# A four-layer graph network: three tiles a lap copied in layers 0 to 2, none in layer 3, whose identity products become transposes

**Trace summary.** The page is one execution under the profiler, slowest core; times in us unless marked ns, Lnnn a source line. Parts: engine busy times, 40 slices in busy tenths (PEclk is TensorE's granted clock), DMA queues, the critical chain, the costliest instruction groups (busy, mean ns, idle before and its releaser), DMA issues.

```text
span 8855.8 us, 164932 instructions
## 1 busy us (share of the span) xinstructions
PE 5592.6 (63%) x25938; PEld 4442.9 (50%) x25938; DVE 2253.4 (25%) x6702; ACT 4139.9 (47%) x28115; POOL 6293.4 (71%) x6565
## 2 busy tenths in 40 slices
PE   6777777777333333333333333333599999999999
PEld 5666666666233333333223333323477777777666
DVE  2222222224222222222111111111423222223333
ACT  4555555555354444444444444444445343335454
POOL 7777777775777777777677777777567555556776
PEclk9999999999999999999999999999957555558787
DMA  3222222221233333333111111111234332224343
GB/s 84 53 53 54 54 53 54 53 53 57 78 80 81 81 80 81 81 81 81 44 41 40 40 40 40 40 40 40 70 99 112 85 86 81 82 82 110 103 113 95
DMA packets 477338, 614.65 MB, mean 69 GB/s; under 512 B 210328, under 2 KB 332953, under 8 KB 476441
## 3 DMA queue, kind: packets, MB, share of 16 engines
q0 software_dynamic: 206336, 317.34, 15.2%
q1 hardware_dynamic: 270193, 286.46, 10.9%
q10 hardware_dynamic: 112, 4.92, 0.2%
HBM read 583.57 MB, written 24.58 MB: 69 GB/s over the span
## 4 chain that ended last, share of the span: by engine, by line
POOL 52%; PE 23%; issue 19%; DMA 2%; ACT 1%; DVE 1%; POOLq 1%; ACTq 1%; DVEq 0%; SPq 0%
POOL gat L519 52%; PE ps L596 6%; PE ps L688 6%; PE ps L686 5%; PE ps L589 4%; ACT cols L836 1%; DMA gat<-tab_h,idx 1%; ACTq L831 0%; PE ps L749 0%; PE ps L621 0%; PE ps L614 0%; POOLq L533 0%; DMA drow<-in_dst_cols 0%; PE ps L615 0%; DVE st L1002 0%
## 5 line engine op out<-in xcount | busy, mean ns | idle before, releaser
L589 PE MATMUL ps<-hot,msg 128*96 128x64 f32 x9984 | 1744.1, 350 | 1277.7 <-DVE msg L1128 993.3
L589 PEld LDWEIGHTS ps<-hot,msg 128*96 128x96 f32 x9984 | 1594.0, 259 | 1484.5 <-issue 1123.4
L519 POOL DMA_INDIRECT gat<-tab_a,idx x1612 | 1549.2, 961 | 860.6 <-issue 436.9
L836 ACT ACTIVATE cols<-nodes_b 96x1 f32 x13312 | 1650.9, 194 | 776.3 <-issue 718.2
L836 ACT ACTIVATE cols<-nodes_a 96x1 f32 x13312 | 1665.6, 194 | 710.7 <-issue 698.7
L519 POOL DMA_INDIRECT gat<-tab_h,idx x1612 | 1600.5, 993 | 501.4 <-issue 482.4
L519 POOL DMA_INDIRECT gat<-in_x,idx x1612 | 1552.5, 963 | 508.7 <-issue 490.3
L519 POOL DMA_INDIRECT gat<-tab_x,idx x1612 | 1526.3, 947 | 514.3 <-issue 490.3
L589 PE MATMUL ps<-hot,gat 128*96 128x64 f32 x3328 | 634.7, 372 | 1158.6 <-DMA gat<-tab_x,idx 1156.2
L589 PEld LDWEIGHTS ps<-hot,gat 128*96 128x96 f32 x3328 | 568.8, 275 | 1252.7 <-issue 1126.8
L596 PE MATMUL ps<-w,attr 33*128 33x96 f32 x3328 | 840.0, 431 | 52.8 <-issue 52.8
(11 more groups left out here) (115 smaller groups left out, 3011.7 us busy)
## 6 DMA issues: line engine op xcount, KB each, us to landing
attr<-in_attr SPq DMA_DIRECT2D x832, 192.0 KB
drow<-in_dst_rows SPq DMA_DIRECT2D x416, 128.0 KB
attr<-in_attr0T SPq DMA_DIRECT2D x416, 64.0 KB
gat<-in_x,idx POOLq DMA_INDIRECT x1612
gat<-tab_h,idx POOLq DMA_INDIRECT x1612
gat<-tab_x,idx POOLq DMA_INDIRECT x1612
gat<-tab_a,idx POOLq DMA_INDIRECT x1612
bwin<-tab_b SPq DMA_DIRECT2D x416, 24.0 KB
```

Of the source, the lines that this page charges most:

```text
L519: pool.indirect_dma_start(out=gat[:, to, j * D:(j + 1) * D], out_offset=None, in_=table, in_offset=bass.IndirectOffsetOnAxis(ap=idx[:, ind ...
L589: mm = pe.matmul(ps[b][0:D, 0:WIN], lhs[:, j * D:(j + 1) * D], hot[:, g.slot(4), j * WIN:(j + 1) * WIN], start=(j == 0), stop=(j == J - 1))
L836: ins = act.activation(cols[0:D, column(place):column(place) + 1], XT[l][:, bass.ds(node, 1)], ACT.Identity)
```

**Old kernel.**

| what | value |
| --- | --- |
| the profiled execution's own time | 8857.71 us |
| its span in the trace | 8855.8 us |
| GpSimd (POOL) busy | 6293.4 us, 71% |
| TensorE (PE) busy | 5592.6 us, 63% |
| ScalarE (ACT) busy | 4139.9 us, 47% |
| VectorE (DVE) busy | 2253.4 us, 25% |
| granted TensorE clock, mean of the span | 0.907 |
| the same, 6800 to 8700 us (layer 3) | 0.65 |
| TensorE busy, 6800 to 8700 us | 1838.09 of 1900 us |
| TensorE busy, 2350 to 4100 us (layer 1) | 655.36 of 1750 us |
| VectorE busy, 2350 to 4100 us (layer 1) | 493.83 of 1750 us |

**Computes.**

```python
# layer 0
msg = relu(x[src] + edge_attr_32 @ We + be);  aggr = segment_sum(msg, dst)
h = x + aggr; h = relu(h @ W1 + b1) @ W2 + b2; batch norm; relu
# layer 1
h = gelu(x @ W_pre + b_pre);  msg = h[src] * edge_attr_96;  aggr = segment_sum(msg, dst)
# layer 2
pooled = segment_sum(x[src], dst) + (1 + eps) * x;  ...
# layer 3
e = concatenate([h[src], h[dst]]); e = relu(e @ Wm1 + bm1) @ Wm2 + bm2
m = segment_sum(e * edge_attr_96, dst)
h_new = relu(concatenate([h, m]) @ Wu1 + bu1) @ Wu2 + bu2
# after each layer: x = layernorm(x + layer(x))
```

**Patch.**

`COPIED` goes from 2 to 3, for layers 0 to 2 only: in the last group of a lap three tiles are copied and one is gathered. ScalarE keeps 64 quads (256 columns), VectorE copies the other 32 quads (128 columns). Both engines read the next quad's numbers before they copy the present one. Layer 3 copies nothing and gathers all tiles; its identity products are marked as transposes. The window's first nodes are read four groups at a time. The load of x^T waits for the two `dst` lists, and the first fill of `AGG` is split 2/5 to ScalarE and 3/5 to VectorE instead of half and half.

```diff
-COPIED = 2
+COPIED = 3
...
-        def copied(g):
-            return g.slot(LAP) == LAP - 1
+        def copied(g, l):
+            return l < 3 and g.slot(LAP) == LAP - 1
...
-                return lap_value(g, l, 16 * J)
+                return lap_value(g, l, 16 * J) if l < 3 else g.uses(SLOTS).value(16 * J, 16 * J * (3 * LAPS + 1))
...
-                        if g.slot(LAP) == 4 and g.within(G):
+                        if l < 3 and g.slot(LAP) == 4 and g.within(G):
                             load_list(l, g)
...
-                        if l == 3 and g.within(G) and copied(g):
...
-                        elif l == 3 and g.within(G):
+                        if l == 3 and g.within(G):
...
                                 mm = pe.matmul(ps[4 + b][0:D, j * P:(j + 1) * P],
                                                gat[:, g.slot(SLOTS), j * D:(j + 1) * D], ident[:, :],
-                                               start=False, stop=(j == J - 1))
+                                               start=False, stop=(j == J - 1), is_transpose=True)
...
         def _(act):
+            act.wait_ge(dst_loaded, 32)
             act.dma_start(nodes_a[:, 0:NP], a["xT"]).then_inc(x_loaded, 16)
...
-                for quad in edges_copied(position, 0, ACT_QUADS):
+                def node_numbers(quad):
                     _, nodes = nc.values_load_multi_w_load_instructions(...)
+                    return nodes
+                mine = edges_copied(position, 0, ACT_QUADS)
+                following = node_numbers(mine[0]) if mine else None
+                for quad, after in zip(mine, mine[1:] + [None]):
+                    nodes, following = following, node_numbers(after) if after else None
                     for place, node in zip(quad, nodes):
                         ins = act.activation(cols[0:D, column(place):column(place) + 1],
                                              XT[l][:, bass.ds(node, 1)], ACT.Identity)
...
-                        at = slice(piece * (NP // 4), (piece + 1) * (NP // 4))
+                        at = slice(piece * (NP // 5), (piece + 1) * (NP // 5))
...
-                        if g.within(G):
+                        if l < 3 and g.within(G):
                             copy_columns(l, g)
...
+                mine = edges_copied(position, ACT_QUADS, QUADS)
+                following = node_numbers(mine[0]) if mine else None
+                for quad, after in zip(mine, mine[1:] + [None]):
+                    nodes, following = following, node_numbers(after) if after else None
                     for place, node in zip(quad, nodes):
                         ins = dve.tensor_copy(cols[0:D, column(place):column(place) + 1],
                                               XT[l][:, bass.ds(node, 1)])
...
             def add_window(l, g):
-                first = dve.value_load(first_i[0:1, bass.ds(g.value(), 1)], min_val=0, max_val=N)
+                if g.slot(QUAD) == 0:
+                    _, firsts[:] = nc.values_load_multi_w_load_instructions(
+                        first_i[0:1, bass.ds(g.value(), QUAD)], engines=(mybir.EngineType.DVE,), ...)
+                first = firsts[g.slot(QUAD)]
                 dve.wait_ge(seg_done, g.value(1, l * G + 1))
...
-                        if ACT_QUADS < QUADS and s.within(G):
+                        if ACT_QUADS < QUADS and l < 3 and s.within(G):
                             copy_columns(l, s)
```

More of the change, by code:

```diff
@@ L335, in slot_value, with gat_slot @@
             return g.uses(SLOTS).value(per, per * (layers * (G // SLOTS) + 1))
-        def copied(g):
-            return g.slot(LAP) == LAP - 1
-        def gat_slot(g):
-            return SLOTS if copied(g) else g.slot(SLOTS)
+        def copied(g, l):
+            return l < 3 and g.slot(LAP) == LAP - 1
+        def gat_slot(g, l):
+            return SLOTS if copied(g, l) else g.slot(SLOTS)
         def lap_value(g, l, per=1, plus=1):
@@ L348, in gathered_value @@
         def gathered_value(g, l):
-            if copied(g):
+            if copied(g, l):
                 return lap_value(g, l, 16 * (J - COPIED))
             if g.slot(SLOTS) == SLOTS - 1:
-                return lap_value(g, l, 16 * J)
+                return lap_value(g, l, 16 * J) if l < 3 else g.uses(SLOTS).value(16 * J, 16 * J * (3 * LAPS + 1))
             return slot_value(g, l, 16 * J)
@@ L524, in gather_group @@
             def gather_group(l, table, g, early=False):
-                q = gat_slot(g)
-                if copied(g) and COPIED == J:
+                q = gat_slot(g, l)
+                if copied(g, l) and COPIED == J:
                     return
@@ L534, in gather_group @@
                 pool.nop(nofuse=True)
-                gather(table, q, g.slot(LAP), gathered[q], COPIED if copied(g) else 0)
+                gather(table, q, g.slot(LAP), gathered[q], COPIED if copied(g, l) else 0)
             for g in range(SLOTS):
@@ L663, in _ @@
                         g = s.back(1)
-                        if l == 3 and g.within(G) and copied(g):
[L665 to L679, removed]
-                                                   start=False, stop=(j == J - 1))
-                            mm.then_inc(pre_ready, 1)
-                        elif l == 3 and g.within(G):
+                        if l == 3 and g.within(G):
                             b, rs = g.slot(2), g.slot(ROWSLOTS)
@@ L699, in _ @@
                             if l == 2:
-                                q = gat_slot(g)
-                                if not copied(g) or COPIED < J:
+                                q = gat_slot(g, l)
+                                if not copied(g, l) or COPIED < J:
                                     pe.wait_ge(gathered[q], gathered_value(g, l))
-                                if copied(g):
+                                if copied(g, l):
                                     pe.wait_ge(rows_made, lap_value(g, l))
@@ L871, in _ @@
                             mlp_chunk(l, c, stage)
-                        if g.within(G):
+                        if l < 3 and g.within(G):
                             copy_columns(l, g)
-                            if l < 3 and g.slot(LAP) == COPY_STEPS:
+                            if g.slot(LAP) == COPY_STEPS:
                                 write_rows(l, g)
@@ L969, in copy_columns, with node_numbers @@
                     dve.nop(nofuse=True)
-                for quad in edges_copied(position, ACT_QUADS, QUADS):
+                def node_numbers(quad):
                     _, nodes = nc.values_load_multi_w_load_instructions(
@@ L986, in build_hot @@
                                   ALU.is_equal).then_inc(hot_ready, 1)
+            firsts = [None] * QUAD
             def add_window(l, g):
-                first = dve.value_load(first_i[0:1, bass.ds(g.value(), 1)], min_val=0, max_val=N)
+                if g.slot(QUAD) == 0:
+                    _, firsts[:] = nc.values_load_multi_w_load_instructions(
+                        first_i[0:1, bass.ds(g.value(), QUAD)], engines=(mybir.EngineType.DVE,),
+                        min_val=0, max_val=N,
+                        skip_runtime_bounds_check_because="the least of a group's dst, which are 0 to N")
+                first = firsts[g.slot(QUAD)]
                 dve.wait_ge(seg_done, g.value(1, l * G + 1))
@@ L1105, in _ @@
                 if l < 3:
-                    for piece in range(2, 4):
-                        at = slice(piece * (NP // 4), (piece + 1) * (NP // 4))
+                    for piece in range(2, 5):
+                        at = slice(piece * (NP // 5), (piece + 1) * (NP // 5))
                         ins = dve.tensor_scalar(AGG[l][:, at], XT[l][:, at], 1.0 if l < 2 else bnv[:, 7:8], None,
@@ L1116, in _ @@
                             build_hot(l, s)
-                            to = gat_slot(s)
-                            if l < 2 and (not copied(s) or COPIED < J):
+                            to = gat_slot(s, l)
+                            if l < 2 and (not copied(s, l) or COPIED < J):
                                 dve.wait_ge(gathered[to], gathered_value(s, l))
-                            if l < 2 and copied(s):
+                            if l < 2 and copied(s, l):
                                 dve.wait_ge(rows_made, lap_value(s, l))
```

**Predicted.** GpSimd's gathers were taken to bound layers 0 to 2 and, after the change, layer 3; the profiled 8,857 us less 100, 297 and 8 us became 8,452, plus 30 us for stretched gathers: 8,480 us, between 8,390 and 8,630.

**Outcome.** Change in run time: +1.1%.

The changed kernel takes 8898.42 us (median of five runs, 8897.23 to 8914.9), against 8847.55 us before (five runs, 8753.49 to 9106.2). The ratio is 1.0111 with a 95% interval of 1.0059 to 1.0164: within 2% of before and slightly slower, where 8,390 to 8,630 us was forecast, 4 to 7% under the 9018.33 us known then. The ratio compares fast runs alone, and the two longest runs of before, 9018.33 and 9106.2 us, count as slow. The changed kernel's runs lie within 18 us of each other; those of before spread over 350 us.

The account below looks back on a forecast made before the run.

Parts of the forecast that it names:

- Layers 0 to 2 are bound by the gathers, and 26 fewer a layer give 100 us: Layers 0 to 2: GpSimd's gather issue sets the pace; 26 fewer gathers each at 3.85 us save 100 us, all on the path.
- 30 us for gathers that stretch beside VectorE's new copies: Whole kernel: 30 us added to the forecast of 8,452 us for gathers slowed beside VectorE's new copies.
- VectorE has room for 128 copies a lap: Layers 0 to 2: VectorE's 2.5 quads a step take 3.2 us beside 1.3 of its own, 4.5 of 5 us, fitting narrowly.
- The strongest way to a slower kernel: Layers 0 to 2: VectorE copies of 0.4 us delay gathers, losing over 1,000 us, near 9,600 us; chance of slower 0.05.
- Earlier `dst` lists give 8 us: Start of the kernel: loading the dst lists earlier saves perhaps 8 us.
- The transposes take 0.8 us off a group of TensorE: Layer 3: eight identity records a group, 207 ns each, become four of 175 ns, taking some 0.8 us off 5.97.
- A group at "about 5.15 at the same clock, and less if idle time lets the clock rise": Layer 3: TensorE's group falls from 5.97 to about 5.15 us at granted clock 0.65, less if idle time raises the clock.
- Layer 3 at the gathers' pace is 2,113 us: Layer 3 becomes bound by gathers at 5.08 us a group: 1,664 gathers at 1.27 us, 2,113 us, 297 less.
- The slower runs of before should fall to the same place: Whole kernel: slower runs of before reach the same time as the others, if TensorE's clock no longer sets layer 3.
- Layer 3 without copies: Layer 3: it gains 52 gathers, giving 1,664 at 1.27 us each.

**Why the prediction was wrong.**

The main cause: with transposes for identity products, TensorE's clock stays at 1.2 GHz through all of layer 3. Before, the granted clock there went back and forth between 1.2 and 2.4 GHz, with a mean of 0.63 from 6700 to 8300 us; after, it was 0.50 from the layer's first gathers to the end. With the transposes taken out and the rest of the change kept, the kernel took 8,537 us, and the mean clock of that stretch was 0.70. With the transposes alone put into the kernel before, it took 9,038 us instead of 8,892 us, at 0.50.

- **Layers 0 to 2 are bound by the gathers, and 26 fewer a layer give 100 us: right.** Their gathers' busy and idle time fell by 127 us, and the time ahead of a gather still ended almost only with GpSimd's own issue.
- **30 us for gathers that stretch beside VectorE's new copies: not seen.** The mean issue time of a gather went from 963, 993 and 947 ns in layers 0, 1 and 2 to 954, 979 and 955 ns.
- **VectorE has room for 128 copies a lap: right, with room to spare.** A quad, four copies and the load of their node numbers, was priced at 1.28 us. In layer 1 a copy took 150 ns, 120 ns of it not shared with the next, and the numbers cost 0.24 us a quad (137.5 us for 576 quads), so some 0.72 us. VectorE still waited 457 us for gathered rows between 2600 and 4000 us. The strongest way to a slower kernel, copies of 0.4 us each, was looked for here, and it was the wrong place.
- **Earlier `dst` lists give 8 us: of little weight.** They landed at 10.4 us instead of 34.1 us, and the first gather began at 3.5 us instead of 19.4 us, but ScalarE's first fill of `AGG` began at 50.7 us instead of 54.1 us, and by 100 us only 64 gathers had been issued instead of 61: some 4 us.
- **The transposes take 0.8 us off a group of TensorE: nearly the right size at a fixed clock.** At 1.2 GHz a group went from 6.79 to 5.85 us, by 0.94; the prediction's own rows, 8 x 0.207 - 4 x 0.175, give 0.96.
- **A group at "about 5.15 at the same clock, and less if idle time lets the clock rise": this step failed.** The 5.97 us a group that it began from was no duration at a clock of 0.65. (It follows from TensorE's 268 groups in 1,600 us; the 1,019 gathers named there, at 62 for 16 groups, give 6.08.) It was an average over stretches at 1.2 GHz, 6.79 us a group before node work, and stretches at 2.4 GHz, where TensorE ran 143 records in 20 us instead of 79. The prediction held the mix fixed while it changed the work that brings the mix about, and took idle time as what lets the clock rise. In the trace of before it was the other way: the clock rose at about 6600 us, when TensorE had been busy without a gap since 6430, and fell near 6700 us, when it waited 3.1 us for `hid`, the edge messages' hidden layer that ScalarE writes. Being busy was not enough, for TensorE was busy 1,589 of 1,600 us at 0.50 in the changed kernel. Nor did every wait bring the clock down, for with one more product over 128 rows in each group TensorE waited about 0.85 us in most groups at 0.99. At 1.2 GHz throughout, a group takes 5.85 us and about 0.42 us of node work, 6.27 us, more than the gathers' 5.08, so TensorE went on setting layer 3.
- **Layer 3 at the gathers' pace is 2,113 us: the right floor, not reached.** With one more product over 128 rows in each group the clock of the stretch was 0.99, layer 3's gathers took 2,110 us, and the kernel 8,398 us, inside the predicted range. With three of a group's four `Wm2` products left out, the clock stayed at 0.51 and the gathers took 2,106 us. Either a clock of 2.4 GHz or 1.4 us less work a group would have made the forecast true; the change gave neither.
- **"The slower runs of before should fall to the same place": the spread went, but at the slow end.** The changed kernel has none of the full clock in layer 3, and its five runs lie within 18 us. That runs of before differ by 350 us because they differ in how much of layer 3 has the full clock fits their mean clock over the whole span: five of seven on one chip, with 0.885 to 0.921, rank by it from 9,031 down to 8,721 us. Layer 3 by itself was read in one profile of before only.
- **Layer 3 without copies: the prediction counted only the 52 gathers more.** With products in place of the transposes, layer 3 took 2,276 us from its first gather to the end, against 2,440 before. TensorE's waits for `hid`, 44 us in the trace of before, were gone, and the mean clock was 0.70 against 0.63. That the missing copies do this is likely and was not tried apart.

Transposes do not hold the clock down by being there. With four transposes beside four full identity products the kernel took 8,397 us at 0.96, and with two transposes and two products 8,495 us at 0.66. What the changed group lacks is other work, and not any work: a second product of `bwin` and `hotT`, over 64 rows, left the clock at 0.50 and the kernel at 9,622 us, while one with as many columns over 128 rows brought it to 0.99. That the 0/1 data of `hotT` make the difference is unlikely, since the identity products, which brought it to 0.96, have a 0/1 operand too. How the chip weighs rows, data and transposes against each other the runs do not show.

The Trainium skill has a rule that bears on this: its page "TensorE: Matmul & The Clock Gate", in the section on PE-mode transpose, says that the full clock does not engage for transposes. The traces agree where the transposes replace products, 0.70 with products and 0.50 with transposes in their place. They differ where other work stands beside them: with one more product over 128 rows the transposes do run at full clock, 0.64 us for four instead of 1.09.

**What to carry to other kernels.**

Where the granted clock of a stretch is neither half nor full, split the stretch before pricing work in it: take the duration at either level, and ask what the change does to the work that keeps the clock up. Cheaper instructions on an engine that is bound at 1.2 GHz can cost the stretches at 2.4 GHz; it is worth trying to replace half of them (8,495 us here), or to cut TensorE's work until it keeps up with its supplier even at the low clock (8,435 us here, with results left out). A kernel whose runs spread over some per cent, while those of a small variant of it agree to 0.2%, may be one where the clock decides. And look at what TensorE waits for at the moment the clock falls: before, that was mostly ScalarE's `hid`, and not the gathers.

**What was not expected of the hardware.**

- Adding work made the kernel faster: 416 products of 512 columns over 128 rows, whose results are thrown away, took the changed kernel from 8,898 to 8,398 us. The two were not run side by side; next to the second the kernel before took 8,691 us. Products with as many columns over 64 rows took it to 9,622 us.
- A low clock cost nothing where TensorE wasn't the limit. In the profile of the kernel before with transposes, layers 1 and 2 ran at 0.50 too, and the first gather of layer 3 began at 6398.2 us, against 6415.6 us in the kernel before with the clock at 1.00 up to there. That profile's run had a mean clock of 0.625 and the three other runs 0.854, and all four lie within 2.2 us.
